# Two-layer graph attention on one core: when finished banks are read out, and how the masks are shared between two engines

## The chip, the core and the metric

The kernel runs on one core of a Trainium2 chip. The number of interest is the device time of one execution in microseconds (us). Engines are named as the profile names them: PE is TensorE (matrix products; PEld is its loading of weights), DVE is VectorE, ACT is ScalarE, POOL is GpSimd, SP is the engine that issues most DMAs.

## What is computed

There are 8192 nodes with 128 features each, and a dense 8192 x 8192 adjacency matrix of zeros and ones. Both layers are graph attention: layer 0 with two heads of 64 features, layer 1 with eight heads of 16. Cut to what matters, layer 1 is

```python
h = jnp.maximum(_layernorm(x, axis=-1), 0.0)
hh = (h @ W_w.T + W_b).reshape(n, H, HD)                 # n = 8192, H = 8, HD = 16
scores = s_src[:, :, None] + s_dst[:, None, :] + a_b[0]
scores = jax.nn.leaky_relu(scores, negative_slope=0.2)
scores = jnp.where(adjacency[None, :, :] == 0, -1e9, scores)
attn = jax.nn.softmax(scores, axis=-1)
x = x + elu(jnp.einsum('hij,jhd->ihd', attn, hh).reshape(n, 128) + h)
```

The exponential of a leaky ReLU of a sum is one product of two factors where the sum is positive, and another product where it is negative. So an n x n matrix of weights is never made. The kernel needs only, for each head and each pair of nodes, one bit for "is an edge" and one for "the sum is negative", and multiplies matrices of such bits with rows of weighted features.

## The kernel before

**Stages.** A prologue, the main part of layer 0, a second prologue, the main part of layer 1, and a short final stage follow each other. The change touches the main part of layer 1 alone, which takes over half of the time.

**Tiling of layer 1.** Target nodes are taken in four chunks of 2048 (`NR` = 4, loop variable `c`). A chunk has eight sweeps, one for each head (`h`), and a sweep has 16 groups (`k`, `NG1` = 16) of 512 source nodes, that is four blocks (`GJ1` = 4, `j`). That makes 32 sweeps and 512 groups. A group needs:

- the adjacency bits of the group (`adj8`, one DMA of 1 MB on SP's queue), in one of `SLOTS` = 4 buffers;
- a mask (`mask8`, also 4 buffers): for each of the four blocks one comparison of 128 x 2048 elements. Some are made on ACT (`side1_act`, line 939, an activation with the function Sign), the rest on DVE (`compare1`, line 957). `on_act(k)` says how many of the four go to ACT: two, and three in the groups of the tuple `SHARED` (line 42);
- an AND of mask and adjacency on DVE (`keep1`, line 970, 128 x 2048 words of 32 bits);
- 72 matmuls on PE: 8 with the adjacency itself as weights (line 1061, 408 columns, into the banks t = 0 and 1), then 64 with the mask (line 1068, 102 columns, into the banks t = 2 to 5).

**Banks.** A sweep sums into six PSUM banks, `sum_bank(h, t)`, in turn out of eight. The next sweep has two fresh banks for t = 0 and 1; its banks t = 2, 3, 4, 5 are the ones that the finished sweep used for t = 0, 1, 2, 3. When a sweep is done, DVE reads its six banks out (`take_sums`, line 986, a reduction from 408 to 136 columns for each) into `stageA` and `stageM`, and each read releases a bank (`bank_free`). Then POOL scales and adds the staged sums (`main1_pool`, eight operations, lines 1133 to 1140).

**Who waits for whom.** A comparison for group g (ACT's or DVE's) waits until PE is done with group g - 4 (`masks_free`). The AND of group g waits for both engines' comparisons and for the adjacency. PE's mask part of group g waits for that AND (`mask_ready`); in group 0 of a sweep each bank is waited for too. A read of bank t = 2, 3 or 4 of a finished sweep waits until PE has finished that bank in group 15 (`sums_ready`). Each engine works its program in the order in which it is written. DVE's order is set by `span` in `main1_dve`: for each group the comparisons of the *next* group, then the AND of this one; behind the first AND of a sweep come reads of the sweep before, and behind the second AND the rest of these. At the seventh group of each chunk but the first, DVE also normalises the chunk before (`normalise1`).

Of the kernel before, what the change touches and what calls it, by code (L numbers as in the profile page):

```python
# [29 lines left out]
H1, HD1 = 8, 16  # L30
# [8 lines left out]
S0 = 2  # L39
AHEAD0 = 2  # L40
DVE0 = ((3, 0), (3, 1))
SHARED = (1, 4, 7, 10, 13)
WIDE = 4
CW = WIDE * CH
IW = WIDE * IB
# [2 lines left out]
def gat_kernel(nc, x, adj, W1, b1, W2, b2, W3, W3T, b3, a, Ww, WwT, Wb, aw, ab, ident_in, out):  # L48
# [14 lines left out]
    with ctx:  # L63
# [132 lines left out]
        def wait_alone(eng, s, value):  # L196


            eng.wait_ge(s, value)
            eng.sem_inc(passed[id(eng)], 1)  # L200
# [447 lines left out]
        def at(c, per, k):  # L648

            return c * per + k  # L650
# [259 lines left out]
        SUMS = 6  # L910
# [17 lines left out]
        def sum_bank(h, t):  # L928
            return bank[(SUMS * h + t) % 8]

        def on_act(k):
            return GJ1 // 2 + (k in SHARED)

# [16 lines left out]
        def compare1(c, h, k):  # L950

            if k == 0:
                wait_alone(dve, s1_in[h % 2], at(c, 16 * H1 // 2, 16 * (h // 2 + 1)))
            wait_alone(dve, masks_free, at(c, SPAN, h * NG1 + k + 1))
            s1 = s1bc1[h % 2].rearrange("p (a n) -> p a n", a=WIDE)
            for j in range(on_act(k), GJ1):
                last = nc.vector.tensor_scalar(mask8[k % SLOTS][:, :, j // PAIR, :, j % PAIR], s1,  # L957
                                               s2_all[:, k * GJ1 + j, h:h + 1], 0.0, ALU.add, ALU.is_lt, saturate=False)
            last.then_inc(side_dve, 1)
# [4 lines left out]
        def keep1(c, h, k):  # L964

            wait_alone(dve, adj_in[k % SLOTS], at(c, 16 * SPAN // SLOTS, 16 * (h * NG1 // SLOTS + k // SLOTS + 1)))
            wait_alone(dve, side_act, at(c, SPAN, h * NG1 + k + 1))
            wait_alone(dve, side_dve, at(c, SPAN, h * NG1 + k + 1))
            m = words1(mask8[k % SLOTS])
            nc.vector.tensor_tensor(m, m, words1(adj8[k % SLOTS]), ALU.bitwise_and).then_inc(mask_ready, 1)  # L970

        def take_sums(c, h, banks):

            if 0 in banks:
                wait_alone(dve, stage_free, at(c, H1, h + 1))
            for t in banks:
                if t == 1:
                    wait_alone(dve, adj_free, at(c, SPAN, (h + 1) * NG1 + SLOTS))
                elif t == SUMS - 1:
                    wait_alone(dve, masks_free, at(c, SPAN, (h + 1) * NG1 + SLOTS))  # L980
                else:
                    wait_alone(dve, sums_ready, at(c, H1 * (SUMS - 2), h * (SUMS - 2) + (1 if t == 0 else t)))
                dst = stageA[:, t, :, :] if t < PER_SWEEP else \
                    stageM[:, (t - PER_SWEEP) * 4:(t - PER_SWEEP + 1) * 4, :, :].rearrange("p i s k -> p (i s) k")
                src = sum_bank(h, t)[:, 0:4 * M1].rearrange("p (s t k) -> p s k t", t=PARTS, k=K1)
                nc.vector.reduce_sum(dst, src, axis=AX.X).then_inc(bank_free, 1)  # L986

        def normalise1(c):

            n = [0]  # L990

            def chain(ins):
                n[0] += 1
                ins.then_inc(agg_dve, 1)
                wait_alone(dve, agg_dve, at(c, H1 + 3, n[0]))

            wait_alone(dve, agg_summed, at(c, 1, 1))
            sv = sumV[:, 0:H1 * K1].rearrange("p (h k) -> p h k", k=K1)
            spare = stageM.rearrange("p i s k -> p (i s k)")[:, 0:IW * 2 * HD1].rearrange("p (i h d) -> p i h d", h=2, d=HD1)
            chain(nc.vector.tensor_scalar(flag1, acc_den, 0.0, None, ALU.is_equal))  # L1000
            chain(nc.vector.scalar_tensor_tensor(out=acc_den, in0=flag1, scalar=float(N), in1=acc_den,
                                                 op0=ALU.mult, op1=ALU.add))
            for h in range(0, H1, 2):
                v = sv[:, h:h + 2, 0:HD1].unsqueeze(1).to_broadcast([P, IW, 2, HD1])
                chain(nc.vector.tensor_tensor(spare, v, bc(flag1[:, :, h:h + 2], HD1), ALU.mult))
                chain(nc.vector.tensor_tensor(acc_num[:, :, h:h + 2, :], acc_num[:, :, h:h + 2, :], spare, ALU.add))
            chain(nc.vector.reciprocal(rec1, acc_den))
            nc.vector.tensor_tensor(acc_num, acc_num, bc(rec1, HD1), ALU.mult).then_inc(agg_ready, 1)

        def main1_dve():  # L1010
            def span(c, before):

                for h in range(H1):
                    for k in range(NG1):
                        if k < NG1 - 1:
                            compare1(c, h, k + 1)
                        elif h < H1 - 1:
                            compare1(c, h + 1, 0)
                        else:
                            following(c)  # L1020
                        keep1(c, h, k)
                        if k < 2 and h > 0:
                            take_sums(c, h - 1, ((0, 1), range(2, SUMS))[k])
                        elif k < 2 and before is not None:
                            take_sums(before, H1 - 1, ((0, 1), range(2, SUMS))[k])
                        if k == NORM_AT and h == 0 and before is not None:
                            normalise1(before)

            def following(c):
                if not (isinstance(c, int) and c == NR - 1):  # L1030
                    compare1(c + 1, 0, 0)

            compare1(0, 0, 0)
            span(0, None)
            with dve.Fori(1, NR - 1) as c:
                span(c, c - 1)
            span(NR - 1, NR - 2)
            take_sums(NR - 1, H1 - 1, range(SUMS))
# [280 lines left out]
```

## Time and profile before

| what | us |
|---|---|
| median of three executions | 4269.71 (4255.19 to 4277.36) |
| the profiled execution | 4265.39 |
| its span, first to last instruction | 4263.7 |
| first AND of layer 1 | at 1829.91 |
| last matmul record of layer 1 ends | at about 4206 |
| one sweep of 16 groups in layer 1 | 73.2 |

The profile's page gives, for each engine, the time in which it was busy, as a share of the span. A share over the whole span mixes stages with different limits, so what matters here is read from windows within layer 1, and from the list of instructions in order of time around the place where one sweep ends and the next begins. In such a list a row that holds several instructions (x2, x4) gives the time from the start of the first to the end of the last. On DVE and ACT the end of one instruction overlaps the start of the next by some 0.08 to 0.1 us, so what an instruction costs its engine is the distance between starts.

### The profile page before, as it was taken

What the parts mean: (1) busy time and instruction counts of PE and PEld (TensorE: products, weight loads), DVE (VectorE), ACT (ScalarE), POOL (GpSimd) and SP (SyncE); (2) the same over time, 40 slices, a digit from 0 to 9 for tenths busy, and PEclk for the clock granted to TensorE, in tenths of its full rate; (3) what the DMA queues carried; (4) which work ended last, traced back from release to release, by engine and by line L of the source; (5) the groups of instructions that cost most, each with busy time, mean ns of one, the idle gap of its engine ahead of it and who ended that gap; (6) DMA issues with size and microseconds to landing.
All of it is one profiled execution on the core that took longest, in us unless ns stands there. A gap on an engine that the chain in (4) does not pass through costs nothing.

```text
span 4263.7 us, 128357 instructions
## 1 busy us (share of the span) xinstructions
PE 3808.5 (89%) x53730; PEld 3390.3 (80%) x53730; DVE 3589.0 (84%) x3087; ACT 3392.6 (80%) x3073; POOL 1309.4 (31%) x1322
## 2 busy tenths in 40 slices
PE   4399999999999997389999999999899999999994
PEld 2399999999999997268888777887778887787873
DVE  8566565666666666899999999999999999999998
ACT  4566666666666664599999999999899999999994
POOL 6334344444443444712121212112121212212120
PEclk8699999999999998789999999999999999999997
DMA  1789998999999894167777777777677777777776
GB/s 44 99 137 155 144 155 143 143 144 159 148 144 154 141 140 122 66 208 245 248 243 248 239 237 245 246 249 244 229 249 245 249 241 238 240 246 246 245 236 227
DMA packets 613400, 829.57 MB, mean 195 GB/s; under 512 B 285166, under 2 KB 294128, under 8 KB 600112
## 3 DMA queue, kind: packets, MB, share of 16 engines
q1 hardware_dynamic: 569528, 733.56, 57.3%
q0 software_dynamic: 37728, 78.39, 17.3%
q10 hardware_dynamic: 5538, 8.85, 0.8%
q8 instruction: 464, 7.60, 0.7%
q14 instruction: 142, 1.16, 0.1%
HBM read 871.76 MB, written 83.17 MB: 224 GB/s over the span
## 4 chain that ended last, share of the span: by engine, by line
PE 66%; ACT 12%; issue 9%; DVE 9%; POOL 2%; DMA 1%; SPq 1%; POOLq 1%; DVEq 0%; ACTq 0%
PE bank L789 33%; PE bank L1068 22%; ACT work L939 11%; PE bank L1061 10%; DVE work L957 2%; DVE work L970 2%; POOL work L389 1%; DVE work L444 1%; POOLq L204 1%; DVE Xt L448 1%; PE bank L578 1%; SPq L805 0%; DVE work L986 0%; DMA work<-adjT 0%; PE bank L558 0%
## 5 line engine op out<-in xcount | busy, mean ns | idle before, releaser
L939 ACT ACTIVATE work<-work,s_all 128x2048 int8<-128x2048 f32 x1184 | 2253.2, 1993 | 121.1 <-PE bank L1068 114.9
L1068 PEld LDWEIGHTS bank<-Xt,work 128*128 128x128 fp8e4 x32768 | 1548.0, 98 | 206.4 <-issue 126.3
L1068 PE MATMUL bank<-Xt,work 128*128 128x102 bf16 x32768 | 1585.8, 209 | 104.2 <-DVE work L986 61.8
L789 PE MATMUL bank<-Xt,work 128*128 128x195 bf16 x16384 | 1443.5, 250 | 116.0 <-DVE work L745 67.6
L789 PEld LDWEIGHTS bank<-Xt,work 128*128 128x128 fp8e4 x16384 | 1431.8, 99 | 127.8 <-issue 119.9
L669 ACT ACTIVATE work<-work,s_all 128x512 int8<-128x512 f32 x1536 | 967.7, 713 | 427.4 <-PE bank L789 382.2
L970 DVE TENSOR_TENSOR work<-work 128x2048 int32<-128x2048 int32 x512 | 1211.6, 2366 | 3.8 <-ACT work L939 3.8
L957 DVE TENSOR_SCALAR work<-work,s_all 128x2048 fp8e4<-128x2048 f32 x864 | 1112.7, 1320 | 5.1 <-DMA work<-s_rows 5.1
L1061 PE MATMUL bank<-Xt,work 128*128 128x408 bf16 x4096 | 839.1, 346 | 51.0 <-PEq L1045 36.8
L740 DVE TENSOR_TENSOR work<-work 128x1024 int32<-128x1024 int32 x256 | 333.8, 1304 | 485.9 <-ACT work L669 270.1
L1061 PEld LDWEIGHTS bank<-Xt,work 128*128 128x128 fp8e4 x4096 | 370.8, 97 | 322.7 <-issue 64.6
L1133 POOL TENSOR_TENSOR x_in<-x_in,Ai 128x272 f32<-128x272 f32 x32 | 45.3, 1416 | 1831.5 <-DVE work L986 1831.5
L745 DVE TENSOR_TENSOR work<-work 128x1024 int32<-128x1024 int32 x256 | 331.2, 1294 | 0.1
L723 DVE TENSOR_SCALAR work<-work,s_all 128x512 fp8e4<-128x512 f32 x512 | 268.6, 567 | 67.7 <-PE bank L789 42.0
L862 POOL TENSOR_TENSOR work<-work,Ai 128x390 f32<-128x390 f32 x60 | 51.2, 854 | 513.6 <-ACT work L687 510.3
L658 POOL DMA_DIRECT2D work<-in_adj x128 | 94.5, 741 | 227.4 <-DMA work<-work 154.5
L389 POOL TENSOR_TENSOR work<-work 128x256 f32<-128x256 f32 x128 | 109.0, 870 | 58.9 <-ACT work L514 38.2
L687 ACT COPY work<-bank 128x390 f32<-128x390 f32 x64 | 26.4, 498 | 107.3 <-PE bank L789 107.3
L578 PE MATMUL bank<-wcat,work 128*128 128x132 f32 (+1 forms) x256 | 41.7, 335 | 65.2 <-DVE work L454 65.2
L578 PEld LDWEIGHTS bank<-wcat,work 128*128 128x128 f32 x256 | 40.1, 238 | 66.4 <-DVE work L454 66.4
L1135 POOL TENSOR_TENSOR work<-work,Ai 128x272 f32<-128x272 f32 x32 | 84.9, 2653 | 0.0
L864 POOL TENSOR_TENSOR w<-work 128x390 f32<-128x390 f32 x60 | 75.8, 1263 | 10.7 <-POOL work L863 10.7
(109 smaller groups left out, 1581.2 us busy)
## 6 DMA issues: line engine op xcount, KB each, us to landing
work<-adjT SPq DMA_DIRECT2D x512, 1024.0 KB, 5.3
work<-in_adj POOLq DMA_DIRECT2D x128, 512.0 KB, 13.2
adjT<-work SPq DMA_DIRECT2D x64, 1024.0 KB, 4.9
work<-s_rows SPq DMA_DIRECT2D x32, 1024.0 KB, 7.7
work<-s_rows ACTq DMA_DIRECT2D x16, 512.0 KB, 10.9
work<-x_dram SPq DMA_DIRECT2D x16, 512.0 KB, 6.4
work<-in_x SPq DMA_DIRECT2D x8, 512.0 KB, 9.7
work<-work SPq DMA_TRANSPOSE x256, 4.7
```

Source lines behind the costliest of these rows:

```text
L389: pool.tensor_tensor(o[:, :, :, t, 0:HD], Vv.rearrange("p b (h d) -> p b h d", h=H), bc(bexp[:, bl, 0:H, t], HD), ALU.mult)
L578: last = nc.tensor.matmul(bank[t % 4][:, b * p.VW:(b + 1) * p.VW], hT[:, (2 * t + b) * P:(2 * t + b + 1) * P], wcat[p.l][:, 0:p.VW], start ...
L669: last = nc.scalar.activation(mminus[k % SLOTS][:, h, j // PAIR, :, j % PAIR].bitcast(i8), s1bc0[slot][:, h, :], ACT.Sign, bias=s2_all[:, ...
L723: last = nc.vector.tensor_scalar(mminus[k % SLOTS][:, h, j // PAIR, :, j % PAIR], s1bc0[slot][:, h, :], s2_all[:, k * GJ0 + j, h:h + 1], 0 ...
L740: nc.vector.tensor_tensor(m, m, adj_words0(k), ALU.bitwise_and).then_inc(minus_ready0, 1)
L745: nc.vector.tensor_tensor(words0(mplus[k % SLOTS]), words0(mminus[k % SLOTS]), adj_words0(k), ALU.bitwise_xor).then_inc(plus_ready0, 1)
L789: last = nc.tensor.matmul(bank[n][:, t * PARTS * K0:(t + 1) * PARTS * K0], m[k % SLOTS][:, h, j // PAIR, i * P:(i + 1) * P, j % PAIR], X0[ ...
L939: last = nc.scalar.activation(mask8[k % SLOTS][:, :, j // PAIR, :, j % PAIR].bitcast(i8), s1, ACT.Sign, bias=s2_all[:, k * GJ1 + j, h:h + 1])
L957: last = nc.vector.tensor_scalar(mask8[k % SLOTS][:, :, j // PAIR, :, j % PAIR], s1, s2_all[:, k * GJ1 + j, h:h + 1], 0.0, ALU.add, ALU.is ...
L970: nc.vector.tensor_tensor(m, m, words1(adj8[k % SLOTS]), ALU.bitwise_and).then_inc(mask_ready, 1)
L1061: last = nc.tensor.matmul(acc[:, 0:H1 * PARTS * K1].rearrange("p (h k) -> p h k", h=H1), adj8[k % SLOTS][:, i // IB, j // PAIR, i % IB * P ...
L1068: last = nc.tensor.matmul(acc[:, n * M1:(n + 1) * M1], mask8[k % SLOTS][:, i // IB, j // PAIR, i % IB * P:(i % IB + 1) * P, j % PAIR], X1[ ...
```

## The change

Two edits, both in layer 1.

1. The groups in which ACT makes a third comparison, and DVE one instead of two, were 1, 4, 7, 10, 13 (five in sixteen). They become 2, 4, 7, 9, 12, 14 (six).
2. The reads of a finished sweep's banks were split two and four: banks 0 and 1 behind the first AND of the next sweep, 2 to 5 behind the second. They become four and two: banks 0 to 3 behind the first AND, 4 and 5 behind the second.

```diff
-SHARED = (1, 4, 7, 10, 13)
+SHARED = (2, 4, 7, 9, 12, 14)
...
                         if k < 2 and h > 0:
-                            take_sums(c, h - 1, ((0, 1), range(2, SUMS))[k])
+                            take_sums(c, h - 1, (range(4), range(4, SUMS))[k])
                         elif k < 2 and before is not None:
-                            take_sums(before, H1 - 1, ((0, 1), range(2, SUMS))[k])
+                            take_sums(before, H1 - 1, (range(4), range(4, SUMS))[k])
```

The programs of PE, POOL and SP stay as they were. On DVE, where one sweep ends and the next begins, the order before was as follows. L957 is a comparison, L970 an AND, L986 a read of banks; the AND just ahead of the first read is that of group 0, and `x_in` and `work` hold the two staging areas.

```order
L957 TENSOR_SCALAR work<-work,s_all 128x4x512 x2
L970 TENSOR_TENSOR work<-work 128x2048
L957 TENSOR_SCALAR work<-work,s_all 128x4x512
L970 TENSOR_TENSOR work<-work 128x2048
L986 TENSOR_REDUCE x_in<-bank 128x136 x2
L957 TENSOR_SCALAR work<-work,s_all 128x4x512 x2
L970 TENSOR_TENSOR work<-work 128x2048
L986 TENSOR_REDUCE work<-bank 128x136 x4
L957 TENSOR_SCALAR work<-work,s_all 128x4x512 x2
L970 TENSOR_TENSOR work<-work 128x2048
L957 TENSOR_SCALAR work<-work,s_all 128x4x512
```

In the changed program the same place on DVE reads:

```order
L957 TENSOR_SCALAR work<-work,s_all 128x4x512 x2
L970 TENSOR_TENSOR work<-work 128x2048
L957 TENSOR_SCALAR work<-work,s_all 128x4x512 x2
L970 TENSOR_TENSOR work<-work 128x2048
L986 TENSOR_REDUCE x_in<-bank 128x136 x2
L986 TENSOR_REDUCE work<-bank 128x136 x2
L957 TENSOR_SCALAR work<-work,s_all 128x4x512
L970 TENSOR_TENSOR work<-work 128x2048
L986 TENSOR_REDUCE work<-bank 128x136 x2
L957 TENSOR_SCALAR work<-work,s_all 128x4x512 x2
L970 TENSOR_TENSOR work<-work 128x2048
L957 TENSOR_SCALAR work<-work,s_all 128x4x512
```

Two of the reads have moved up past one comparison and one AND; the comparison that was left to ACT in group 1 is now left to it in group 2. From the last read on, the two orders are the same for the next few instructions.

On ACT, the first groups of a sweep before (the rows between are its waits' bookkeeping):

```order
L939 ACTIVATE work<-work,s_all 128x4x512 x2
L199 REGISTER_ALU
L939 ACTIVATE work<-work,s_all 128x4x512 x3
L199 REGISTER_ALU
L939 ACTIVATE work<-work,s_all 128x4x512 x2
L199 REGISTER_ALU
L939 ACTIVATE work<-work,s_all 128x4x512 x2
L199 REGISTER_ALU
L939 ACTIVATE work<-work,s_all 128x4x512 x3
```

and in the changed program:

```order
L939 ACTIVATE work<-work,s_all 128x4x512 x2
L199 REGISTER_ALU
L939 ACTIVATE work<-work,s_all 128x4x512 x2
L199 REGISTER_ALU
L939 ACTIVATE work<-work,s_all 128x4x512 x3
L199 REGISTER_ALU
L939 ACTIVATE work<-work,s_all 128x4x512 x2
L199 REGISTER_ALU
L939 ACTIVATE work<-work,s_all 128x4x512 x3
```

The first group of three has moved from group 1 to group 2, and over a sweep ACT has 38 activations where it had 37, DVE 26 comparisons where it had 27.

## Rows read from the trace of the kernel before

**Rows 1.** The page's chain that ended last, by engine, then by line.
```profile
PE 66%; ACT 12%; issue 9%; DVE 9%; POOL 2%; DMA 1%; SPq 1%; POOLq 1%; DVEq 0%; ACTq 0%
```

**Rows 2.** Busy time in one window (us, busy and count by engine, granted clock).
```profile
2591.00:2884.00 293.00, 282.37 (x4617) 235.51 (x4615) 293.00 (x197) 281.96 (x149) 59.39 (x33) 0.99 0.76 246
```

**Rows 3.** Groups of one line, 2153 to 2886 us: busy, mean ns, idle and releaser.
```profile
L939 ACT ACTIVATE work<-work,s_all 128x2048 int8<-128x2048 f32 x366 | 696.9, 1994 | 38.4 <-PE bank L1068 38.4
...
L970 DVE TENSOR_TENSOR work<-work 128x2048 int32<-128x2048 int32 x159 | 376.8, 2370 | 0.0
L957 DVE TENSOR_SCALAR work<-work,s_all 128x2048 fp8e4<-128x2048 f32 x267 | 344.4, 1322 | 0.0
```

**Rows 4.** DVE in order of time (start, length), four sweep boundaries.
```profile
2415.72 1.06 DVE L986 TENSOR_REDUCE x_in<-bank 128x136 f32<-128x408 f32 x2
...
2499.85 1.05 DVE L986 TENSOR_REDUCE x_in<-bank 128x136 f32<-128x408 f32 x2
...
2865.79 1.05 DVE L986 TENSOR_REDUCE x_in<-bank 128x136 f32<-128x408 f32 x2
...
3012.16 1.05 DVE L986 TENSOR_REDUCE x_in<-bank 128x136 f32<-128x408 f32 x2
```

**Rows 5.** DVE in order of time from group 14 to the boundary near 2939.
```profile
2928.79 2.28 DVE L970 TENSOR_TENSOR work<-work 128x2048 int32<-128x2048 int32 x1
...
2933.38 2.28 DVE L970 TENSOR_TENSOR work<-work 128x2048 int32<-128x2048 int32 x1
2935.58 1.27 DVE L957 TENSOR_SCALAR work<-work,s_all 128x2048 fp8e4<-128x2048 f32 x1
2936.78 2.28 DVE L970 TENSOR_TENSOR work<-work 128x2048 int32<-128x2048 int32 x1
2938.98 1.06 DVE L986 TENSOR_REDUCE x_in<-bank 128x136 f32<-128x408 f32 x2
2939.96 2.47 DVE L957 TENSOR_SCALAR work<-work,s_all 128x2048 fp8e4<-128x2048 f32 x2
2942.35 2.28 DVE L970 TENSOR_TENSOR work<-work 128x2048 int32<-128x2048 int32 x1
2944.55 2.04 DVE L986 TENSOR_REDUCE work<-bank 128x136 f32<-128x408 f32 x4
2946.52 2.86 DVE L957 TENSOR_SCALAR work<-work,s_all 128x2048 fp8e4<-128x2048 f32 x2
2949.30 2.76 DVE L970 TENSOR_TENSOR work<-work 128x2048 int32<-128x2048 int32 x1
```

**Rows 6.** ACT in order of time; in brackets its idle time before and the releaser.
```profile
2900.96 43.75 ACT L939 ACTIVATE work<-work,s_all 128x2048 int8<-128x2048 f32 x23 [0.43 <-PE bank L1068]
2946.99 13.37 ACT L939 ACTIVATE work<-work,s_all 128x2048 int8<-128x2048 f32 x7 [2.28 <-PE bank L1068]
```

**Rows 7.** PE in order of time at the same boundary.
```profile
2936.85 3.05 PE L1068 MATMUL bank<-Xt,work 128*128 128x102 bf16 x64
2939.74 1.61 PE L1061 MATMUL bank<-Xt,work 128*128 128x408 bf16 x8
2941.19 1.60 PE L1068 MATMUL bank<-Xt,work 128*128 128x102 bf16 x32
2945.27 1.60 PE L1068 MATMUL bank<-Xt,work 128*128 128x102 bf16 x32 [2.48 <-DVE work L986]
```

**Rows 8.** POOL's third operation: in a sweep, and after the last one.
```profile
2949.87 2.71 POOL L1135 TENSOR_TENSOR work<-work,Ai 128x272 f32<-128x272 f32 x1
...
4208.24 0.67 POOL L1135 TENSOR_TENSOR work<-work,Ai 128x272 f32<-128x272 f32 x1
```

**Rows 9.** The start of layer 1: two engines in order of time, then DVE's waits.
```profile
1825.72 3.68 DVE L957 TENSOR_SCALAR work<-work,s_all 128x2048 fp8e4<-128x2048 f32 x3 [5.12 <-DMA work<-s_rows]
...
1829.91 2.29 DVE L970 TENSOR_TENSOR work<-work 128x2048 int32<-128x2048 int32 x1 [0.50 <-ACT work L939]
...
DVE work L970 <- ACT work L939: 3.8, 6, 1.0
```

## What the change does to the time: the prediction

> **What bounds the kernel now.** I read the chain of work that ended last first. It puts 66% of the span on PE and 9% on DVE [rows 1], which invites the reading that layer 1 waits for PE and that PE's stall where sweeps meet is what to remove. The windows speak against it. In 293 us of layer 1, about four sweeps, PE is busy for 282.4 us, ACT for 282.0 and DVE for all 293.00 [rows 2]; the groups by line give DVE's ANDs and comparisons no idle time at all over ten sweeps [rows 3]. DVE's own clockwork confirms it: its first read of banks comes at 2865.79, 2938.98 and 3012.16, so the sweep lasts 73.19 and 73.18 us [rows 4, 5], although PE's trailing and stalling differ from sweep to sweep. DVE never waits; the others wait for it through their four buffers.
>
> DVE's sweep can be counted out. Two comparisons and an AND take 4.59 us (2928.79 to 2933.38), one comparison and an AND 3.40 (2933.38 to 2936.78), so a comparison is 1.19 and an AND 2.20; a read of a bank is 0.49 (four from 2944.55 to 2946.52) [rows 5]. Eleven groups of the first kind, five of the second and six reads are 50.5 + 17.0 + 2.95 = 70.4 us. The other 2.75 us of 73.19 are slowdown beside POOL's eight operations, which start with the last read: the AND of 2.28 us becomes 2.76 [rows 5].
>
> The two engines behind DVE are close. ACT's 23 activations without a break take 43.75 us, the last of them 1.99, so one costs (43.75 - 1.99)/22 = 1.898 us [rows 3, 6] and 37 cost 70.2. Its other 3 us a sweep are waits for PE, such as 2.28 and 0.43 us [rows 6]. PE's mask parts of two groups start 4.34 us apart where it is not held up (2936.85 and 2941.19) [rows 7], which is 69.4 for 16.
>
> **The third comparison in six groups.** DVE loses one comparison a sweep: 10 x 4.59 + 6 x 3.40 + 2.95 + 2.75 = 72.0 us, 1.19 less than before. ACT gains an activation: 38 x 1.898 = 72.1 us. The two are now level to 0.1 us, and PE with 69.4 stays under both. So the sweep should last 72.0 to 72.1 us, if ACT's waits go.
>
> They should go, since they are the slack of an engine that runs ahead of PE by all four buffers. Before, ACT was ready for group 4 at 2944.71 and got its buffer at 2946.99, 2.28 us later [rows 6], when PE had finished group 0, which it did only at 2946.87 because a bank was missing for 2.48 us [rows 7]. After it, ACT carries 1.9 us more work in each sweep and comes later to that place, and the bank is no longer missing.
>
> **Four banks behind the first AND.** The number of reads, 6 x 0.49 us, is the same, so on DVE the move costs nothing by itself. What it moves past each other: two reads (0.98 us) now stand ahead of the AND of group 1, and that AND with its comparison (3.4 us) no longer stands ahead of the reads. PE's stall of 2.48 us ends, since PE waited for the third read, which ended at about 2945.1, and in the new order that read ends near 2940.5, before PE wants the bank at 2942.6 (half way through the mask part that starts at 2941.19) [rows 5, 7]. PE is not the bound, so those 2.5 us are worth nothing in time beyond giving ACT its buffer earlier. The AND of group 1 starts 5.37 us behind that of group 0 (2.20 + 1.97 + 1.19) instead of 5.57; nobody is worse off. POOL starts with the last read, in both orders ahead of two comparisons, an AND, one comparison and an AND, so I leave its 2.75 us as they are. Their unknown is bounded by the rows: between nothing, and POOL's eight operations in full, six of which take some 0.67 us when alone [rows 8] and two little, some 4.5 us; that is -2.75 to +1.75 us a sweep. I take zero, as the order of instructions beside POOL is unchanged.
>
> What is new is a possible wait on DVE: the reads of banks 2 and 3 follow the first AND at once and need PE to have finished these banks in group 15. DVE comes to them 3.18 and 3.67 us behind the start of that AND (2.20 + 0.98, + 0.49): 2939.96 and 2940.45. PE's mask part of group 15 started at 2936.85, and a quarter of it, 0.76 us, fills one bank: 2937.6 and 2938.4 [rows 5, 7]. Some 2 us of room are left, so this costs nothing; queued behind it, if the room ends, is all of DVE's chain, and with it everything.
>
> **Start and end.** The first sweep is different: there are no reads and no POOL, DVE needs only 67.5 us, and its six waits of 3.8 us are for ACT [rows 9]. ACT's extra activation costs 1.9 us there instead of saving 1.2. The first AND also has four comparisons ahead of it instead of three, and starts 4.8 us behind 1825.72 instead of 4.2: +0.6 [rows 9]. In the seven sweeps up to the first normalisation ACT's 72.1 may lead DVE's 72.0: up to +0.9. A sweep with a normalisation lasts 84.13 us (2415.72 to 2499.85) [rows 4]; the 10.9 us more are DVE's and stay, and they give ACT its lead back.
>
> **The sum.** 31 x 1.19 = 36.9 us less, 1.9 + 0.6 + 0.9 = 3.4 more: 33.5, say 34 us less. Against the profiled execution's own 4265.4 that is 4231; that execution is 4 us under the median of 4269.7, and 34 less than the median is **4236 us**, -0.8%.
>
> **Rivals.**
>
> *ACT becomes the bound and keeps its waits (slower).* A comparison costs 1.19 us on DVE and 1.90 on ACT, so the change adds work to the pair. The Trainium skill (ScalarE: Activation LUTs, Rules for kernel authors) would have simple arithmetic on VectorE rather than ScalarE; it speaks of bf16, and here, in f32, the trace agrees on the direction. What decides here is ACT's slack, 73.19 - 70.2 = 3.0 us. If ACT still waited for PE by 2.7 us a sweep as near 2900 and 2947 [rows 6], its sweep would be 72.1 + 2.7 = 74.8, and the time 31 x 1.6 = 50 us longer: 4320. It turns against the change from a wait of 1.1 us a sweep. Against it: the stall from which the long wait comes is gone. 5%.
>
> *DVE waits in the early reads (no change).* If PE trailed DVE at the end of a sweep by over 2 us more than in [rows 7], reads 3 and 4 would wait, and 1.2 us of waiting would eat the gain: 4262 to 4275. PE does fall back late in a sweep, 4.34 us a group against a mean of some 4.2 for DVE where nothing disturbs it. But the new order puts a group of 4.59 where one of 3.40 stood, just ahead of the boundary. 9%.
>
> *POOL costs DVE less (faster still).* Beside each other both engines lose: DVE's AND takes 2.76 instead of 2.28 us [rows 5], POOL's operation 2.71 instead of 0.67 [rows 8]. The Trainium skill (SBUF — State Buffer, Who interferes with whom) says that the one that comes first holds the shared ports for its whole instruction while the other is blocked; by that rule the trace agrees, and the phase between the two would matter. As a mechanism of this kernel: if the new phase at POOL's start saved one of the half-microsecond blocks (2.76 - 2.28) a sweep, 31 x 0.5 = 15 us more would go: 4220. The same shift the other way gives 4251. 7% for each.
>
> *The forecast*, 72.0 to 72.1 us a sweep: 72%.
>
> **How the numbers follow.** Predicted is the forecast, 4236. Executions of the kernel before spread over 4255 to 4277, so its own range is 4224 to 4250. The range takes in the POOL cases on both sides and part of the no-change case: 4215 to 4262. A measurement can tell about 0.5%, 21 us, from no change: faster is the forecast, the better POOL case and half of the worse, 0.83; same is the other half and the waiting reads, 0.12; slower 0.05.
>
> **What the changed profile would show.** DVE still busy for the whole of windows in layer 1, 26 comparisons and 16 ANDs a sweep, the distance between first reads 72.0 to 72.1, and 82.9 with a normalisation: then the count is right. ACT nearly without waits for PE, at 1.90 us an activation. No wait of PE for a bank read in group 0. It would be wrong if DVE showed idle time ahead of reads (released by PE) or ahead of ANDs (released by ACT) of more than 0.2 us a sweep, or if a sweep took 73 us with DVE full, which would mean that its instructions got longer.

## The result, and the profile after

The changed kernel takes 4240.9 us in the median (4226.54 to 4252.32, ten executions), the kernel before 4267.1 over as many. The ratio is 0.9933, with a 95% interval from 0.9919 to 0.9947: 26 us, or 0.7%, faster, with 4236 and 0.8% predicted. The profiled execution took 4234.1 us, 31 less than that of before.

Executions of either kernel differ by up to 26 us among themselves, so medians are a blunt tool for a change of this size. Within the traces the main part of layer 1 can be compared by itself. From its first AND to its last (before: 1829.91 to 4196.84) it took 2366.9 us, and now 2335.3: 31.6 us less.

The chain that ended last names PE even more than before (PE 73%, where [rows 1] has 66%), although PE's own work has not changed:

```profile
PE 73%; DVE 13%; issue 6%; ACT 3%; DMA 2%; POOL 2%; SPq 1%; POOLq 1%; DVEq 0%; ACTq 0%
```

The same window as in [rows 2], 2591 to 2884 us, by engine (PE, PEld, DVE, ACT, POOL; then the granted clock):

```profile
2591.00:2884.00 293.00, 284.62 (x4700) 237.12 (x4697) 293.00 (x196) 293.00 (x156) 59.16 (x32) 1.00 0.76 249
```

DVE is still busy for all 293 us, and now ACT is too, where it had 282.0. PE's clock is granted in full in this window (0.99 before).

DVE in order of time at a sweep boundary, from the AND of group 0 on, with the first read of the next boundary as the last row; it answers to [rows 5]:

```profile
2849.89 2.27 DVE L970 TENSOR_TENSOR work<-work 128x2048 int32<-128x2048 int32 x1
2852.09 1.05 DVE L986 TENSOR_REDUCE x_in<-bank 128x136 f32<-128x408 f32 x2
2853.07 1.05 DVE L986 TENSOR_REDUCE work<-bank 128x136 f32<-128x408 f32 x2
2854.05 1.27 DVE L957 TENSOR_SCALAR work<-work,s_all 128x2048 fp8e4<-128x2048 f32 x1
2855.25 2.27 DVE L970 TENSOR_TENSOR work<-work 128x2048 int32<-128x2048 int32 x1
2857.45 1.05 DVE L986 TENSOR_REDUCE work<-bank 128x136 f32<-128x408 f32 x2
2858.43 2.86 DVE L957 TENSOR_SCALAR work<-work,s_all 128x2048 fp8e4<-128x2048 f32 x2
2861.21 2.76 DVE L970 TENSOR_TENSOR work<-work 128x2048 int32<-128x2048 int32 x1
...
2924.10 1.06 DVE L986 TENSOR_REDUCE x_in<-bank 128x136 f32<-128x408 f32 x2
```

From 2852.09 to 2924.10 are 72.01 us, where [rows 4] has 73.19. The reads follow each other at 0.49 us without any wait, and behind the last of them the comparison pair and the AND are slowed to 2.86 and 2.76 us, to the hundredth what they were.

PE at the same place, to be held against [rows 7]:

```profile
2850.13 3.07 PE L1068 MATMUL bank<-Xt,work 128*128 128x102 bf16 x64
...
2854.48 3.05 PE L1068 MATMUL bank<-Xt,work 128*128 128x102 bf16 x64
```

The mask part of group 0 runs through in 3.05 us; the pause of 2.48 us for a bank is gone. Of the 28 such pauses in the trace before, one is left, of 0.84 us at the first boundary of layer 1. ACT around it, in place of [rows 6]:

```profile
2599.09 301.34 ACT L939 ACTIVATE work<-work,s_all 128x2048 int8<-128x2048 f32 x159
```

That is four sweeps without one break, and (301.34 - 1.99)/158 = 1.895 us an activation.

One thing had no counterpart before. DVE near the end of the second chunk, in brackets its idle time:

```profile
2995.83 2.48 DVE L957 TENSOR_SCALAR work<-work,s_all 128x2048 fp8e4<-128x2048 f32 x2 [4.27 <-issue]
```

"issue" means that nothing in the profile released it. That sweep lasted 76.3 us instead of 72.0.

### The profile page after: what moved, and what is told of

Read it like the earlier page. It is cut to its first block, busy times and chain, and to the rows that moved or that the text cites. A ratio compares the mean times of both kernels' runs of the same rounds, so it can differ in the third digit from the quotient of the medians.

```text
span 4232.4 us, 128357 instructions
## 1 busy us (share of the span) xinstructions
PE 3790.2 (90%) x53730; PEld 3369.2 (80%) x53730; DVE 3553.4 (84%) x3055; ACT 3443.6 (81%) x3105; POOL 1304.8 (31%) x1322
## 4 chain that ended last, share of the span: by engine, by line
PE 73%; DVE 13%; issue 6%; ACT 3%; DMA 2%; POOL 2%; SPq 1%; POOLq 1%; DVEq 0%; ACTq 0%
PE bank L789 31%; PE bank L1068 28%; PE bank L1061 12%; DVE work L970 4%; DVE work L957 3%; ACT work L939 2%; POOL work L389 1%; SPq L805 1%; DVE work L444 1%; PE bank L578 1%; POOLq L204 1%; DVE Xt L448 1%; DMA work<-in_adj 1%; DMA work<-adjT 1%; DVE work L986 1%
## 5 line engine op out<-in xcount | busy, mean ns | idle before, releaser
L939 ACT ACTIVATE work<-work,s_all 128x2048 int8<-128x2048 f32 x1216 | 2304.2, 1994 | 41.4 <-PE bank L1068 35.6
L970 DVE TENSOR_TENSOR work<-work 128x2048 int32<-128x2048 int32 x512 | 1210.9, 2365 | 6.2 <-ACT work L939 6.2
L957 DVE TENSOR_SCALAR work<-work,s_all 128x2048 fp8e4<-128x2048 f32 x832 | 1076.0, 1324 | 9.5 <-DMA work<-s_rows 5.0
```

Of the source, the lines that this page charges most:

```text
L939: last = nc.scalar.activation(mask8[k % SLOTS][:, :, j // PAIR, :, j % PAIR].bitcast(i8), s1, ACT.Sign, bias=s2_all[:, k * GJ1 + j, h:h + 1])
```

## The experiments

Besides the ratio to the kernel before, the traces give for each kernel the time from the first to the last AND of layer 1, and the lengths of its sweeps, as the distances between the ANDs of group 0. An "ordinary" sweep (the most frequent length is given) is neither the first nor one with a normalisation nor the one at the end of the second chunk. "Gap" is DVE's idle time at that end; its waits for other engines elsewhere are named in the text.

| kernel | ratio (95% interval) | first to last AND | ordinary sweep | first sweep | with normalisation | gap |
|---|---|---|---|---|---|---|
| before | 1 | 2366.9 | 73.2 | 71.3 | 84.0 to 84.1 | none |
| the change | 0.9933 (0.9919 to 0.9947) | 2335.3 | 72.0 | 73.0 | 82.8 to 83.1 | 4.27 |
| the change again | 0.9918 (0.9892 to 0.9945) | 2334.0 | 72.0 | 73.0 | 82.8 to 82.9 | 2.63 |
| shared groups only | 0.9921 (0.9895 to 0.9947) | 2334.1 | 72.0 | 73.0 | 82.8 to 83.7 | 1.92 |
| split of reads only | 1.0007 (0.9990 to 1.0023) | 2366.8 | 73.2 | 71.3 | 84.0 to 84.1 | none |
| seven groups | 1.0021 (1.0007 to 1.0035) | 2381.0 | 73.85 | 74.9 | 81.6 | 1.62 |
| POOL's work out | one execution | 2289.8 | 70.46 | 71.3 | 83.1 to 83.5 | none |
| loop written out | 0.9925 (0.9908 to 0.9942) | 2331.9 | 72.0 | 73.0 | 83.0 to 83.1 | none |
| ACT relieved at the end | one execution | 2335.7 | 72.0 | 73.0 | 82.8 to 82.9 | none |
| balanced | 0.9896 (0.9876 to 0.9917) | 2324.5 | 72.0 | 68.7 | 80.8 to 81.6 | 2.15 |
| balanced, written out | 0.9896 (0.9880 to 0.9912) | 2322.5 | 72.0 | 68.7 | 80.4 to 82.2 | none |

**Which half of the change counts.** Two kernels have one of the two edits each. Shared groups only:

```diff
-SHARED = (1, 4, 7, 10, 13)
+SHARED = (2, 4, 7, 9, 12, 14)
```

> Only the six groups with a third comparison on ACT; bank reads split two and four as before. My theory (DVE is full and sets the sweep, PE's stall between sweeps is worth nothing): sweep 72.0 us, the whole gain of the change, 0.9925 to 0.9940 of the time before; PE still stalls 1.7 to 2.5 us in group 0 for a bank. Rival (PE's stall between sweeps was on the path): less than half of the gain, 0.997 or more, sweep 72.6 us or more.

Split of reads only:

```diff
-take_sums(c, h - 1, ((0, 1), range(2, SUMS))[k])
+take_sums(c, h - 1, (range(4), range(4, SUMS))[k])
```

(the other call of `take_sums` likewise)

> Only the bank reads split four and two; third comparison in the old five groups. My theory: sweep 73.19 us as before, ratio 0.999 to 1.001, PE's stall in group 0 gone and the falls of the granted clock between sweeps gone with it, ACT's waits for PE moved but not smaller in sum. Rival: a sweep of 72.6 us or less, ratio 0.997 or less.

The first has the whole gain, 0.9921, and sweeps of 72.0 us; the second has none, 1.0007, and sweeps of 73.2. PE with the shared groups only, in group 0 of a sweep:

```profile
2861.83 1.60 PE L1068 MATMUL bank<-Xt,work 128*128 128x102 bf16 x32
2864.53 1.60 PE L1068 MATMUL bank<-Xt,work 128*128 128x102 bf16 x32 [1.10 <-DVE work L986]
```

and with the split only, at the same place of a sweep:

```profile
2940.36 3.04 PE L1068 MATMUL bank<-Xt,work 128*128 128x102 bf16 x64
```

So the kernel that keeps the pause for a bank has the gain, and the one that loses the pause has nothing of it. The pause was 0.96 to 1.40 us in the first (apart from one of 2.52 us and one of 0.66), less than the 1.7 to 2.5 I had expected: by the program's order one comparison less (1.19 us) stands ahead of the read that PE waits for. With the split only, ACT's waits for PE were 112.3 us over the rest of layer 1 against 114.9 before: moved, not smaller. The falls of PE's granted clock to the lower level, which I had expected to go with the pause, stayed in that kernel: 14 between 1850 and 4150 us, 17 before. With the shared groups only there were 6, all about the normalisations. So it was the new shares that ended them, not the missing pause. Nor did such a fall cost anything before: the first sweeps of 73.2 us alternate between one with a fall (at 1909.1, 2055.9, 2202.6 and 2349.4) and one without, and all of them last 73.18 to 73.20 us.

**The change once more.**

> The change itself once more. Ordinary sweeps 72.0 us. The idle stretch of 4.3 us on DVE at the end of the second chunk, which nothing in the trace explains: if it belongs to the change it comes back at the same place and the sum of ordinary gains is cut by it in each execution; if it is a chance event of one execution it is absent, layer 1 is 35 to 36 us shorter than before, and the ratio is 0.9920 to 0.9945 all the same.

```profile
3005.82 2.49 DVE L957 TENSOR_SCALAR work<-work,s_all 128x2048 fp8e4<-128x2048 f32 x2 [2.63 <-issue]
```

The gap is back at the same place, with another length. It is also in the kernel with shared groups only (1.92 us), and not in the kernel with the old groups and the new split. (In the kernel with shared groups only the view names PE as the releaser, since PE ended group 14 at 2999.90. The comparison needs no more than PE's group 13, which ended at 2995.57, before DVE fell idle at 2998.90.) It belongs to the change, and to the shared groups in it.

**Is ACT level with DVE?** If the count is right, one more comparison for ACT must make it the bound.

```diff
-SHARED = (2, 4, 7, 9, 12, 14)
+SHARED = (2, 4, 6, 8, 10, 12, 14)
```

> Seven of sixteen groups (2, 4, 6, 8, 10, 12, 14) with a third comparison on ACT, new split. My theory (DVE and ACT level at six groups): ACT is now the bound with 39 x 1.895 = 73.9 us a sweep, DVE waits for it about 3 us a sweep, ratio 1.001 to 1.003 (8 us slower than before). Rival (ACT has room, DVE alone counts): 70.8 us a sweep, ratio 0.985 to 0.988.

The sweep is 73.85 us, which is 39 x 1.894, and the kernel is slower than before, 1.0021. DVE, with less to do than ever, waits: 2.57 us in an ordinary sweep, where about 3 were expected, and 104 times, 67.1 us in sum, by the list of waits of most of layer 1 (total, times, longest):

```profile
DVE work L970 <- ACT work L939: 67.1, 104, 1.0
```

The sweeps with a normalisation got shorter, 81.6 us, since there DVE is the fuller one. Six groups is the optimum of a single number for all sweeps, and its neighbours on both sides cost: 73.2 us a sweep at five, 73.85 at seven.

**What POOL costs DVE.** In the kernel before, POOL's eight operations a sweep were replaced by three of at most 16 elements a partition. The sums of layer 1 are thereby left out, so this kernel serves to measure only:

```diff
-pool.tensor_tensor(stageA, stageA, bc(Ai[:, pair, :], K1), ALU.mult)
...
-chain(pool.tensor_tensor(acc_den[:, :, h], acc_den[:, :, h], stageM[:, :, 0, HD1], ALU.add))
+chain(pool.tensor_tensor(acc_den[:, 0:1, h], acc_den[:, 0:1, h], stageM[:, 0:1, 0, HD1], ALU.add))
+chain(pool.tensor_tensor(acc_den[:, 1:2, h], acc_den[:, 1:2, h], stageM[:, 1:2, 0, HD1], ALU.add))
+chain(pool.tensor_tensor(acc_den[:, 2:3, h], acc_den[:, 2:3, h], stageM[:, 2:3, 0, HD1], ALU.add))
```

> The kernel before, with POOL's eight operations of each sweep in layer 1 replaced by three of 1 to 16 elements a partition (the sums of layer 1 are left out of the result). It measures what POOL costs DVE. My count: a sweep of 73.19 - 2.75 = 70.4 us, DVE still full, ACT at 70.1 us a sweep nearly level, so 70.4 to 70.7 us, and all ANDs at 2.28 us. Rival (the 2.75 us are not POOL's doing): the sweep stays at 73.2 us and ANDs behind the last read stay at 2.76 us.

DVE behind the last read of a sweep, for comparison with the end of [rows 5]:

```profile
2838.53 2.49 DVE L957 TENSOR_SCALAR work<-work,s_all 128x2048 fp8e4<-128x2048 f32 x2
2840.92 2.29 DVE L970 TENSOR_TENSOR work<-work 128x2048 int32<-128x2048 int32 x1
```

The pair takes 2.49 us instead of 2.86, the AND 2.29 instead of 2.76, and the sweep 70.46 instead of 73.19: 2.73 us are POOL's doing, as the count had left over. In the changed kernel they can be counted singly: behind the last read at 2857.45 six rows of DVE (a row is an AND, a comparison or a pair of them) are slowed, by 0.39 to 0.51 us each and 2.74 in sum. The Trainium skill (SBUF — State Buffer, Who interferes with whom) has GpSimd and VectorE share ports that one of them holds for a whole instruction; that each slowed row loses about half a microsecond once, less than the 0.65 to 0.69 us that POOL's larger operations take alone, agrees with it.

**What the gap on DVE is.** The records of DVE's sequencer, which the profile does not count as busy, show a branch there: DVE's program has the second and third chunk as a loop, and the gap is where it goes back. They name line 1035, the loop's, for the changed kernel:

```profile
L1035 DVEq COMPARE_BRANCH  x2: 55/59/63, 2988.3 to 3578.8; - x2
```

The branch itself takes 0.06 us. The times around the first of the two, the one that is taken, in us (the next sequencer instruction; the end of the work that DVE had queued by then):

```
kernel                     branch    next instruction   queued work ends   gap
before                     3002.29   3007.59            3008.84            none
split of reads only        3001.46   3007.04            3008.01            none
the change                 2988.27   2995.60            2991.57            4.27
the change again           2999.13   3005.59            3003.19            2.63
shared groups only         2994.34   3000.59            2998.90            1.92
ACT relieved at the end    2987.75   2994.19            2994.30            none
seven groups               3023.86   3028.25            3026.86            1.62
POOL's work out            2962.99   2968.49            2968.62            none
balanced                   2989.22   2994.41            2992.51            2.15
```

The way back takes 4.4 to 7.3 us, with the old shares and the new alike. What differs is the cover. Before, the sequencer passed the branch with 6.5 us of work still queued on DVE; now it has 3.3, since it must first wait for ACT's comparisons of group 15 (by the records an activation ended at 2987.57, 0.7 us before the branch), and ACT, level with DVE, is no longer ahead. 6.5 us is also all that the order of the program allows: in the kernel before the last wait was for DVE's own comparisons of group 15, which ended at 3002.05, and the branch came at 3002.29. Of the gap of 4.27 us some 3.3 are therefore the lost cover; about 1.0 would have shown even with the old cover, since the way back was long in this execution. The Trainium skill (Runtime: NRT & Kernel Launch, Instruction fetch mechanics) says that a taken branch to a page that isn't loaded has to fetch it first and stalls the engine; it gives no time. The records agree in so far as the delay follows the taken branch and is long only where the loop body is: POOL, with 174 records a round, is back in 0.2 to 0.3 us, ACT with some 570 in 2.9 to 4.2, DVE with some 1200 in 4.4 to 7.3. That the time goes into fetching is not shown by any of them.

Three kernels test this. Two write the loop out, the one of the change and the balanced one below:

```diff
-            with dve.Fori(1, NR - 1) as c:
+            for c in range(1, NR - 1):
                 span(c, c - 1)
```

> The change with DVE's loop over the second and third chunk written out, so that DVE's program has no branch back between them. Theory (the idle 2 to 4 us on DVE there are the way back over the branch, which takes 5 to 7 us until the next instruction, less what DVE has still queued): the gap at the end of the second chunk is gone, that sweep 72.0 us instead of 74.7 to 76.3, first to last AND of layer 1 2331 to 2332 us. Rival (what DVE waits for there is something else, such as a late transfer or code loading in general): the gap stays, or others of its kind appear at other places.

The gap is gone, the sweep at the end of the second chunk lasts 71.99 us, and layer 1 takes 2331.9 us from first to last AND, inside what was expected. Six idle stretches of 0.17 to 0.37 us, 1.6 in sum, appeared elsewhere, two at the start of each of the last three chunks; all are waits for PE, and they are taken up below. The medians can't show 2 to 4 us: 0.9925 against 0.9918 and 0.9933 with the loop.

The other one keeps the loop and moves ACT:

```diff
-            return GJ1 // 2 + (k in SHARED)
+            return GJ1 // 2 + (k in (SHARED if h < H1 - 1 else SHARED[:5]))
```

> The change with its loop, but in the last sweep of each chunk ACT has a third comparison in groups 2, 4, 7, 9, 12 only. The theory says that the way back over the branch is hidden by what DVE has queued when it passes its last wait, the one for ACT's comparisons of group 15; ACT is 1.9 us earlier there. Expected: the branch still takes 5 to 7 us until the next instruction, but DVE's gap shrinks from 2.6 to 4.3 us to between 0 and 2.4 us; the last sweeps of the chunks last 73.2 us plus that gap. Rival (a gap that has nothing to do with ACT's lead): 2.6 us or more as before.

The next instruction still comes 6.4 us after the branch, but 6.5 us of work cover it. DVE in order of time, where the row that had an idle time of 4.27 us now has none above the view's threshold of 0.15:

```profile
2992.02 2.27 DVE L970 TENSOR_TENSOR work<-work 128x2048 int32<-128x2048 int32 x1
2994.42 2.48 DVE L957 TENSOR_SCALAR work<-work,s_all 128x2048 fp8e4<-128x2048 f32 x2
```

In sum nothing is won (2335.7 us), because DVE has one more comparison in each of four sweeps.

**A version that beats both.** Six groups are right for ordinary sweeps and wrong for two other kinds: in the first sweep DVE has no reads and ACT leads, and in the three with a normalisation DVE has 10.9 us more.

```diff
 SHARED = (2, 4, 7, 9, 12, 14)
+SHARED_FIRST = (3, 7, 11, 15)
+SHARED_NORM = (2, 4, 5, 7, 8, 9, 10, 12, 14)
...
-        def on_act(k):
-            return GJ1 // 2 + (k in SHARED)
+        def on_act(c, h, k):
+            own = SHARED if h > 0 else SHARED_FIRST if isinstance(c, int) and c == 0 else SHARED_NORM
+            return GJ1 // 2 + (k in own)
```

(ACT's loop over the chunks runs over the last three, with the first written out.)

> The change, plus another share for two kinds of sweep. First sweep of layer 1 (DVE has no reads, ACT leads): third comparison on ACT in groups 3, 7, 11, 15 only. The three sweeps in which DVE also normalises (10.9 us): in groups 2, 4, 5, 7, 8, 9, 10, 12, 14. Theory (in each sweep the fuller of DVE and ACT sets its length): first sweep 69 us instead of 73.0, normalising sweeps 79.3 instead of 82.8, in sum 13 to 15 us less than the change, ratio to the kernel before 0.989 to 0.991. Rival (in the normalising sweep something else is late, such as PE behind the pause): normalising sweeps stay at 82 us or more.

The first sweep lasts 68.7 us instead of 73.0, those with a normalisation 80.8 to 81.6 instead of 82.8 to 83.1, and the ratio is 0.9896. Layer 1 is 9.5 us shorter than in the repeated run of the change, less than the 13 to 15 expected, which had 79.3 us for a sweep with a normalisation. There DVE now waits for ACT ahead of the normalisation, as here in group 5 and 6,

```profile
2435.52 2.29 DVE L977 TENSOR_TENSOR work<-work 128x2048 int32<-128x2048 int32 x1 [0.29 <-ACT work L942]
...
2439.32 2.29 DVE L977 TENSOR_TENSOR work<-work 128x2048 int32<-128x2048 int32 x1 [0.30 <-ACT work L942]
```

so the extra comparison in group 5 probably came too early; another place for it was not tried. In the other two such sweeps DVE waits for PE too, by the view 0.34 and 1.79 us. That is the rival's mechanism, though not to its 82 us. All waits together are 0.59, 1.58 and 3.04 us in the three. They cover nearly all that the second lacks and all that the third does, but only a part of the 1.5 us of the first; the rest is open. With DVE's loop written out as well:

> The balanced kernel with DVE's loop written out too. Theory: 2 us less than the balanced one, first to last AND 2322 to 2323 us, ratio to the kernel before 0.988 to 0.991. Rival: as in e7, nothing or worse.

2322.5 us from first to last AND, 2 us less, and again 0.9896. The gap of 2.15 us is gone, but the sweep behind it waits 2.34 us for PE. This is the fastest of the complete kernels by its trace; by medians (4223.6 us) it can't be told from the balanced one with the loop (4225.6).

**PE has a loop too.** PE's program turns back at the end of every chunk, in all of these kernels. The record of that branch lasts 4.8 to 5.4 us (7.3 once, in the balanced kernel), and PE, unlike DVE, has almost nothing queued behind it: it falls idle for 4.4 to 5.1 us each time (7.0 in that one case). The kernel before, by its list of waits:

```profile
PE bank L1061 <- issue: 14.2, 3, 4.8
```

There four buffers lie between the two, and DVE waits for nothing. Where DVE's sweep comes nearer to PE's 69.4 us this no longer holds everywhere. With POOL's work out DVE has waits such as the following, ahead of the comparisons behind the ANDs of group 2 and 3, after each of the three branches:

```profile
2408.16 1.29 DVE L957 TENSOR_SCALAR work<-work,s_all 128x2048 fp8e4<-128x2048 f32 x1 [0.78 <-PE bank L1068]
```

These are six waits of 0.74 to 1.06 us. The short waits for PE with the loop written out, those of the two balanced kernels, and two of 1.15 and 0.76 us with the shared groups only (hence its 83.7 us) lie at the same place, two to four groups behind a branch of PE. No kernel with PE's loop written out was run, so this is read from the records and not tested.

## Why the prediction was right, and where its sum was off

*DVE full, PE's pause worth nothing.* Right, and now shown from both sides: shared groups only has the whole gain, split only 1.0007. The chain that ended last, which named PE at 66%, would have led to the wrong half.

*One comparison less is 1.19 us a sweep.* Right: ordinary sweeps went from 73.19 to 72.0.

*ACT level at 72.1 and without waits.* Right for ordinary sweeps. The list of waits has ACT waiting for PE nine times in the rest of layer 1, 35.6 us in sum, where it was 114.9; those nine are in the normalising sweeps, three for each. The rival in which ACT keeps its waits fell, but seven groups showed how near that edge is: one comparison further and the kernel is slower than before.

*The early reads do not wait for PE.* Right; they follow at 0.49 us in all boundaries. One wait of PE for a bank is left (0.84 us), where none was forecast; it costs nothing.

*POOL's 2.75 us unchanged.* Right: 2.73 by taking POOL's work away before, 2.74 row by row after. The prediction gave as its only reason that the order of instructions beside POOL is the same, and held a shift of the phase possible either way; that none showed is in part luck.

*Start.* The first sweep lasted 73.0 instead of 71.3 us: +1.7, with 1.9 put down for it. The first AND came 4.76 us after ACT's first activation instead of 4.16: +0.6, as said. The 0.9 us for ACT's lead in the first seven sweeps was not needed: an activation costs 1.895 us, not 1.898, and those sweeps lasted 72.0.

*The missing term.* The sum had nothing for the loop's branch. With ACT's lead cut, DVE passed the branch with 3.3 us of work queued instead of 6.5, and the way back over it came into the open: 4.27 us in the profiled execution, 2.63 and 1.92 in two others. By name: the step "they should go, since they are the slack of an engine that runs ahead" was right for ACT's waits, but that slack had a second use, which it did not look for. It had let DVE's sequencer run ahead of DVE. With this term the working for layer 1 is 36.9 - 1.7 - 4.3 = 30.9, and 31.6 was measured. Without it the forecast was 34, and 26 came out by medians, with an interval of the ratio that is worth 23 to 35 us. So 34 lies inside the interval, and the medians alone would not have shown that a term was missing.

*What stays open.* The way back took 7.3 and 6.5 us in two executions of the same program, and 4.4 to 6.4 in others; why it varies was not tried. With POOL's work out the third sweep of layer 1 lasted 71.6 instead of 70.46 us, of which a wait of DVE for PE explains 0.77; the rest was not looked into. Nor was what makes up the rest of the difference between the medians (26 us) and the traces (31.6). Layer 1 began anywhere from 1827 to 1844 us in these traces, in kernels that are the same up to there, so the earlier stages scatter by more than that difference.

## What to carry to other kernels

When an engine has no idle time at all over several rounds of a steady loop, count its round out of single instructions; that sum sets the time, whatever the chain of waits names, and moving work off the engine is worth its own duration until the next engine is level. Count the receiver's round in the same way first, and do it apart for each kind of round, since one ratio for all rounds leaves time in those that differ. And the lead that one engine has over another is a cover as well as a waste: before balancing it away, look for what hides behind it, such as the way back of a loop, on the engine itself or on one that feeds it.

## What the runs showed of the hardware that was not expected

A taken branch back on DVE, over a loop body of eight sweeps, put 4.4 to 7.3 us between the branch (0.06 us itself) and the next instruction of the sequencer. It is invisible as long as DVE has that much work queued, and shows up as "issue" when not. In the loop's last round, where the branch is not taken, the next instruction came after 0.1 to 2.7 us and cost nothing; it is a wait for PE, and where it came late it came 0.05 us behind the end of PE's group (3579.37 behind 3579.32 in the change). Other engines have the same delay: 5.4 to 6.5 us on SP, 2.9 to 4.2 on ACT, 4.8 to 7.3 on PE, but 0.2 to 0.3 on POOL, whose loop is the shortest.

PE's granted clock fell to its lower level (1.2 GHz) 17 times in the main part of layer 1 before, mostly behind a sweep boundary, as in this window of the kernel before (the value 0.58 is the granted clock, a mean over the window, in which 3.4 of the 4 us were at the lower level):

```profile
2800.00:2804.00 4.00, 4.00 (x33) 2.46 (x31) 4.00 (x4) 3.03 (x2) 3.52 (x3) 0.58 0.57 238
```

With the new shares it fell 6 times, and the 11 falls less changed nothing in the time: DVE had no wait for PE in either trace, and PE needs 69.4 us of a sweep of 73.2 or 72.0.
